# Expert numbers one block ahead, sends ahead of the last root, and late roots on ScalarE and VectorE in a decoder layer

**Trace summary.** The page is one execution under the profiler, slowest core; times in us unless marked ns, Lnnn a source line. Parts: engine busy times, 40 slices in busy tenths (PEclk is TensorE's granted clock), DMA queues, the critical chain, the costliest instruction groups (busy, mean ns, idle before and its releaser), DMA issues.

```text
span 708.4 us, 25720 instructions
## 1 busy us (share of the span) xinstructions
PE 650.2 (92%) x10344; PEld 554.4 (78%) x10344; DVE 535.6 (76%) x1391; ACT 412.6 (58%) x974; POOL 321.7 (45%) x330
## 2 busy tenths in 40 slices
PE   6999999997999999999999999999599999999960
PEld 3777777776988989999999899978467777777740
DVE  7899999966788788888788998865464444777973
ACT  3677776643665666666666656655445555556630
POOL 4457666526233333331222237774047304772772
PEclk9999999998999999999999999999899999999995
DMA  8222121001300000000000001110612432331322
GB/s 259 84 64 64 44 63 44 3 3 45 93 18 25 24 10 25 25 9 10 11 10 10 3 10 35 36 36 27 167 54 83 117 107 66 88 108 46 90 75 59
DMA packets 52098, 38.10 MB, mean 54 GB/s; under 512 B 3984, under 2 KB 48528, under 8 KB 51984
## 3 DMA queue, kind: packets, MB, share of 16 engines
q1 hardware_dynamic: 47888, 28.07, 13.8%
q0 software_dynamic: 4096, 8.40, 4.1%
HBM read 19.94 MB, written 16.52 MB: 51 GB/s over the span
## 4 chain that ended last, share of the span: by engine, by line
PE 73%; DVE 13%; POOL 4%; issue 3%; ACT 3%; DMA 2%; POOLq 0%; ACTq 0%; DVEq 0%
PE banks L1001 5%; PE banks L1158 5%; PE banks L1028 5%; PE banks L170 4%; PE banks L1003 4%; PE banks L1002 4%; PE banks L226 4%; PE banks L1049 4%; PE banks L1038 3%; POOL ff_back L1685 3%; PE banks L147 3%; PE banks L1160 3%; PE banks L1159 3%; DVE ca_top L1274 2%; DVE ca_prob L1278 2%
## 5 line engine op out<-in xcount | busy, mean ns | idle before, releaser
L1661 POOL TENSOR_TENSOR ca_prob<-ca_prob,ca_rsum 128x1024 f32<-128x1024 f32 x32 | 60.9, 1903 | 163.9 <-DVE ca_rsum L1286 163.8
L1390 DVE TENSOR_TENSOR ff_hidden<-ff_gated,banks 128x256 f32<-128x256 f32 x110 | 46.2, 420 | 63.0 <-ACT ff_gated L1599 62.3
L1685 POOL DMA_INDIRECT ff_back<-y_sorted,rt_pos x64 | 61.3, 958 | 69.0 <-DMA y_sorted<-ff_rows 50.4
L322 POOL TENSOR_TENSOR sa_prob<-sa_logit,sa_top 128x512 f32<-128x512 f32 x64 | 65.4, 1043 | 58.0 <-DVE sa_top L270 58.0
L561 POOL DMA_INDIRECT x_sorted<-act,rt_pos x64 | 62.2, 972 | 47.3 <-DVE rt_pos L546 29.3
L1001 PE MATMUL banks<-ca_t_hi,ca_wqk 128*128 128x256 f32 x256 | 77.7, 303 | 2.9 <-issue 2.0
L1599 ACT ACTIVATE ff_gated<-banks 128x256 f32<-128x256 f32 x110 | 42.2, 384 | 55.6 <-PE banks L1160 55.4
L1003 PE MATMUL banks<-ca_t_lo,ca_wqk 128*128 128x256 f32 x256 | 73.4, 287 | 0.0
L1002 PE MATMUL banks<-ca_t_hi,ca_wqk 128*128 128x256 f32 x256 | 73.3, 286 | 0.0
L1536 ACT ACTIVATE ca_o<-banks 128x512 fp32r<-128x512 f32 x64 | 34.8, 596 | 51.0 <-PE banks L1049 51.0
L1158 PE MATMUL banks<-w_hi,ca_t_hi 128*128 (+1 forms) x110 | 54.5, 495 | 5.9 <-DVE ff_hidden L1390 2.8
(11 more groups left out here) (215 smaller groups left out, 1965.4 us busy)
## 6 DMA issues: line engine op xcount, KB each, us to landing
x_sorted<-zeros SPq DMA_DIRECT2D x9, 512.0 KB, 3.0
ff_rows<-x_sorted SPq DMA_DIRECT2D x8, 512.0 KB, 5.9
y_sorted<-ff_rows SPq DMA_DIRECT2D x8, 512.0 KB, 3.3
ca_cn<-in_ctx SPq DMA_DIRECT2D x16, 128.0 KB, 2.1
ca_w_raw<-in_L_ffn_We SPq DMA_DIRECT2D x16, 128.0 KB, 2.2
w<-in_L_ffn_We SPq DMA_DIRECT2D x2, 512.0 KB, 5.2
x_sorted<-act,rt_pos POOLq DMA_INDIRECT x64, 2.3
ff_back<-y_sorted,rt_pos POOLq DMA_INDIRECT x64, 2.6
```

Source lines behind the costliest of these rows:

```text
L322: nc.gpsimd.tensor_tensor(heads(prob[:, i % 2, part]), heads(logit[:, i % 2, part]), over_keys(top[:, i % 2, hs]), ALU.subtract).then_inc( ...
L1390: nc.vector.tensor_tensor(hidden[:, n % 2, :], gated[:, n % 2, :], ps_u[n % 2][:, FF:2 * FF], ALU.mult).then_inc(f["mul"], 1)
L1661: nc.gpsimd.tensor_tensor(heads(prob[:, p, :]), heads(prob[:, p, :]), over_keys(rsum[:, p, :]), ALU.mult).then_inc(s["norm"], 1)
L1685: nc.gpsimd.indirect_dma_start(back[half][:, kth, t, :], None, h["y"], bass.IndirectOffsetOnAxis(h["pos"][:, kth, t:t + 1], 0)).then_inc(h ...
```

**Timings so far.**

- median of 3 runs: 707.39 us (706.99 to 708.1)
- the profiled execution: 710.11 us, span 708.4 us
- mean granted TensorE clock: 0.972
- busy: TensorE (PE): 650.2 us (92%)
- busy: VectorE (DVE): 535.6 us (76%)
- busy: ScalarE (ACT): 412.6 us (58%)
- busy: GpSimd (POOL): 321.7 us (45%)
- chain that ended last: PE 73%, DVE 13%, POOL 4%, issue 3%, ACT 3%, DMA 2%

**Task.**

```python
def _layernorm(x, axis=-1, eps=1e-05):
    m = jnp.mean(x, axis=axis, keepdims=True)
    v = jnp.var(x, axis=axis, keepdims=True)
    return (x - m) / jnp.sqrt(v + eps)

def _L0_ffn_ref(x, Wg, Ws1, Ws3, Ws2, We1, We3, We2):
    N_SHARED, TOP_K = (1, 2)
    xf = x.reshape(-1, d)                      # 4096 tokens of 128
    gates = jax.nn.sigmoid(xf @ Wg)            # 8 experts
    vals, idx = jax.lax.top_k(gates, TOP_K)
    vals = vals / vals.sum(axis=-1, keepdims=True)
    w = jnp.zeros((T, E), x.dtype).at[jnp.arange(T)[:, None], idx].add(vals)
    shared = jax.nn.silu(xf @ Ws1) * (xf @ Ws3) @ Ws2
    h = jax.nn.silu(jnp.einsum('td,edf->tef', xf, We1)) * jnp.einsum('td,edf->tef', xf, We3)
    routed = jnp.einsum('tef,efd,te->td', h, We2, w)
    out = (shared + routed) / (N_SHARED + TOP_K)

x = _layernorm(x + attn(x, ...))               # 16 heads of 8, causal, ALiBi
x = _layernorm(x + xattn(x, ctx_1024, ...))    # 16 heads of 64
x = _layernorm(x + ffn(x, ...))
```

**Modification.** The register of a routed block is loaded one block ahead, behind the `up` of the block before. The last sends of the first half are all issued before the root `y_scale(15)`. Of the last norm's rstd only the first ten tiles are still computed on GpSimd (add, then power); the other 22 come in three groups instead of five, with a square root on ScalarE, and on VectorE a reciprocal and one Newton step (`z_root`). The normalisation of tiles 10 to 31 moves behind the last block.

```diff
-    LAST = [range(0, FRONT), range(FRONT, SPLIT[0]), range(18, 23), range(23, 28), range(28, 31), range(31, 32)]
+    LAST = [range(0, FRONT), range(FRONT, 23), range(23, 29), range(29, 32)]
...
-    X3_AT = [FRONT + ROUTED + 2 + t for t in range(FRONT)] + [FRONT + ROUTED + 14 + t for t in range(SPLIT[0] - FRONT)]
-    X3_AT += [FRONT + ROUTED + 23 + t for t in range(5)] + [ROUTED_AT[31] + 1] * 5 + [ROUTED_AT[31] + 3] * 4
+    X3_AT = [FRONT + ROUTED + 2 + t for t in range(FRONT)] + [N + 2 + t // 3 for t in range(13)]
+    X3_AT += [N + 7] * 3 + [N + 8] * 3 + [N + 10] * 3
...
-            e = {}
+            e = {0: expert(0)}
             for n in range(N + 2):
                 if n < N:
-                    e[n] = expert(n)
                     up(n, e[n])
+                if n + 1 < N:
+                    e[n + 1] = expert(n + 1)
                 drain(n)
...
+            def z_root(n):
+                ts = slice(LAST[n].start, LAST[n].stop)
+                dve.wait_ge(f["root"], n)
+                root, check = z_rstd[:, ts], z_check[:, ts]
+                nc.vector.reciprocal(root, root).then_inc(f["newton"], 1)
+                dve.wait_ge(f["newton"], 4 * n - 3)
+                nc.vector.tensor_tensor(check, root, root, ALU.mult).then_inc(f["newton"], 1)
+                dve.wait_ge(f["newton"], 4 * n - 2)
+                nc.vector.scalar_tensor_tensor(out=check, in0=z_moments[:, ts, 1], scalar=EPS, in1=check, op0=ALU.add,
+                                               op1=ALU.mult).then_inc(f["newton"], 1)
+                dve.wait_ge(f["newton"], 4 * n - 1)
+                nc.vector.tensor_scalar(check, check, -0.5, 1.5, ALU.mult, ALU.add).then_inc(f["newton"], 1)
+                dve.wait_ge(f["newton"], 4 * n)
+                nc.vector.tensor_tensor(root, root, check, ALU.mult).then_inc(f["rstd"], 1)
+
             def x3(t):
-                dve.wait_ge(f["rstd"], [t in ts for ts in LAST].index(True) + 1)
+                group = [t in ts for ts in LAST].index(True)
+                if group and t == LAST[group].start:
+                    z_root(group)
+                dve.wait_ge(f["rstd"], group + 1)
...
+            actv.preload_act_table(ACT.Sqrt)
+            for ts in LAST[1:]:
+                actv.wait_ge(f["var"], ts.stop)
+                nc.scalar.activation(z_rstd[:, ts.start:ts.stop], z_moments[:, ts.start:ts.stop, 1], ACT.Sqrt,
+                                     bias=eps[:, 0:1]).then_inc(f["root"], 1)
...
             y_scale(14)
-            send(0, SENDS[-1], SENDS[-1] + 7)
+            send(0, SENDS[-1], 2 * SPLIT[0])
             y_scale(15)
-            send(0, SENDS[-1] + 7, 2 * SPLIT[0])
...
-            z_scale(0)
+            z_scale()
             pool.wait_ge(halves[1]["y_out"], 16 * len(CHUNKS[1]))
             for t in range(SPLIT[1]):
                 bring_back(1, t)
-                if t in (6, 9, 12):
-                    z_scale((6, 9, 12).index(t) + 1)
-            z_scale(4)
-            z_scale(5)
```

More of the change, by code:

```diff
@@ L786, in lasting_memory @@
     m.update({"z_stats": sb("ff_z_stats", [P, PAIRS, 6]), "z_moments": sb("ff_z_moments", [P, PAIRS, 2]),
-              "z_rstd": sb("ff_z_rstd", [P, PAIRS]), "first_total": sb("ff_first_total", [P, D])})
+              "z_rstd": sb("ff_z_rstd", [P, PAIRS]), "z_check": sb("ff_z_check", [P, PAIRS]), "first_total": sb("ff_first_total", [P, D])})
     return m
@@ L805, in cross_and_experts @@
         "v", "prob", "pt", "o_hilo", "t_hi", "t_lo", "top", "rsum", "yt", "x2t", "y_stats", "moments", "y_rstd", "w_raw"))
-    gated, hidden, ht, z_stats, z_moments, z_rstd = (m[n] for n in ("gated", "hidden", "ht", "z_stats", "z_moments", "z_rstd"))
+    gated, hidden, ht, z_stats, z_moments, z_rstd, z_check = (m[n] for n in (
+        "gated", "hidden", "ht", "z_stats", "z_moments", "z_rstd", "z_check"))
     back = fm["back"]
@@ L815, in cross_and_experts @@
     f = {n: sem("ff_" + n) for n in ("up", "silu", "mul", "h_ps", "ht", "down", "y", "xt_ps", "hi", "lo", "part", "sum", "st",
-                                     "var", "eps", "rstd", "x3", "stored")}
+                                     "var", "eps", "rstd", "root", "newton", "x3", "stored")}
     x_in = [[sem(f"ff_x_in{n}_{c}") for c in range(len(CHUNKS[n]))] for n in range(2)]
@@ L1686, in bring_back, with z_scale @@
                                                  bass.IndirectOffsetOnAxis(h["pos"][:, kth, t:t + 1], 0)).then_inc(h["back"][t // 2], 16)
-            def z_scale(n):
-                ts = slice(LAST[n].start, LAST[n].stop)
+            def z_scale():
+                ts = slice(LAST[0].start, LAST[0].stop)
                 pool.wait_ge(f["var"], ts.stop)
-                nc.gpsimd.tensor_tensor(z_rstd[:, ts], z_moments[:, ts, 1], eps[:, 0:len(LAST[n])], ALU.add).then_inc(f["eps"], 1)
-                pool.wait_ge(f["eps"], n + 1)
-                nc.gpsimd.tensor_tensor(z_rstd[:, ts], z_rstd[:, ts], power[:, 0:len(LAST[n])], ALU.pow).then_inc(f["rstd"], 1)
+                nc.gpsimd.tensor_tensor(z_rstd[:, ts], z_moments[:, ts, 1], eps[:, 0:len(LAST[0])], ALU.add).then_inc(f["eps"], 1)
+                pool.wait_ge(f["eps"], 1)
+                nc.gpsimd.tensor_tensor(z_rstd[:, ts], z_rstd[:, ts], power[:, 0:len(LAST[0])], ALU.pow).then_inc(f["rstd"], 1)
             const["pool"](pool)
```

**Estimate beforehand.** The prediction took the thread of blocks on TensorE to bound all three changed places. Gains of 6.3 + 12 + 1, about 19 us, gave 688 us, between 683 and 695, faster with 0.95.

**Effect.** The kernel now needs 2.9% less time.

The changed kernel takes 687.39 us (686.09 to 688.02), against 707.39 us before: a ratio of 0.9714, 95% interval 0.9697 to 0.9731, 20 us or 2.9% faster.

What follows compares the result with a forecast made beforehand.

Steps and rivals of the forecast that it cites:

- The sends, predicted at 6.3 us: Last root of the cross attention: issuing the two remaining sends before it closes TensorE's 6.26 us wait for the first sorted rows.
- The loads, predicted at 12 us: Routed blocks on TensorE: loading the expert number one block ahead removes idle time before each block's first matmul, 12 us.
- the load stands behind three issued matmuls, which cover it: TensorE's queue in routed blocks: loaded one block ahead, the 302 ns tensor load is hidden by matmuls already issued.
- upper bound of 17 us: Most the earlier loads could gain: 68 routed blocks times 0.25 us; about half expected where VectorE also adds routed tiles.
- The late roots, predicted at 1 us: Second half's 28 gathers end 5.7 us sooner without roots; VectorE's normalisations and roots after the last block leave 1 us.
- The way to slower, 712 us: Load still stalls the sequencer, sort loses the sends' gain, VectorE's tail costs 5 us more than gathers gain; slower: 0.03.

**Why the prediction was right, and where its terms were not.**

The main cause: the change took three separate costs off one thread, and each came through to the end. Made alone, the sends ahead of the last root gained 6.9 us, the load one block ahead 6.3 us, and the late roots away from GpSimd 6.6 us, each known to about 2.5 us; together 19.8 us, and the whole change 20.0 us (707.39 to 687.39 us). The prediction had 688 us from a sum of 6.3 us for the sends, 12 us for the loads and 1 us for the roots. The first term was right. The other two were not, and that the total came so close is luck: their errors of about 6 us, one each way, cancelled.

**The sends, predicted at 6.3 us: mechanism right, size right within the noise.** GpSimd waited 6.63 us for the variance of the last root with two sends still behind it, and TensorE then 6.26 us for the rows. With the sends first the wait is gone, and the block that meets the first sorted rows takes 1.94 us from multiply to multiply instead of 9.36 us. That is 7.42 us; the 1.2 us beyond the wait, which the prediction left out, go with the clock. Before, TensorE's granted clock was 0.50, its lower level of 1.2 GHz, in the 4 us behind that idle time; after, without the idle time, it is 1.00 in the same stretch. The windows' columns are the stretch, its length, each engine's busy time, PEclk, DMA share and GB/s; before:

```profile
503.00:507.00 4.00, 4.00 (x18) 3.71 (x17) 1.09 (x4) 2.75 (x6) 0.00 (x0) 0.50 1.14 294
```

and after, from the first sorted rows on:

```profile
495.00:499.00 4.00, 3.40 (x25) 2.83 (x24) 2.21 (x7) 3.64 (x7) 0.00 (x0) 1.00 1.21 292
```

The wait itself varies. In the kernel with the load alone and in the one with the roots alone, where the last sends still stand behind the root, it was 5.13 and 5.25 us, again with a granted clock of 0.50 behind it, and the block took 8.23 and 8.35 us. So the sends are worth 6.3 to 7.4 us in these traces.

**The loads, predicted at 12 us: the term that was oversized.** The step that failed is "the load stands behind three issued matmuls, which cover it". They cover only a part. The wait for the load moved from the first matmul of a block to the first of its down projection, and a routed block went from 1.76 us to 1.675 us. In a block of after the next weight load comes 0.9 us behind the start of the load, and the three matmuls fill 0.7 us of that. With 76 of the 78 loads left out, and most rows so sent through another expert, a block takes 1.52 us and the kernel 675.75 us. So the price of a new register was about 0.24 us a block before and is about 0.16 us now. The prediction's upper bound of 17 us was thus right (69 blocks times 0.24 us are 16.6 us); the change took 6 to 6.5 us of it. Its 0.25 us a block came from 5.7 us of idle time ahead of 20 blocks. That came close to the price, but such idle time is no measure of it: nearly all of it is that of weight loads, which overlap the matmuls, and after it is 9.6 us at the new place while the blocks are shorter. The prediction also took off a part of the bound because VectorE adds routed tiles in the later blocks. That reason was wrong: without the loads those blocks too run at 1.52 us.

The Trainium skill (DMA: Bandwidth & Descriptors, "Latency and other measured facts") gives a tensor load a floor of about 600 ns. On TensorE's queue here the median is 302 ns, so the measurement decides. Even so, the load with the sequencer's register step and check behind it (151 and 18 ns) and the gaps between them is too long for the matmuls ahead of it.

**The late roots, predicted at 1 us: the part that was seen was sized right, and another was missed.** The prediction had the gathers end 5.7 us sooner without the roots between them, and a longer queue on VectorE give back all but 1 us. The gathers did end sooner (34.2 us from first to last instead of 39.9 us), and the last normalisation came only 0.93 us sooner behind the last block. Before, VectorE waited 6.1 us for gathers there; after, it waits for none and works almost without a break, so its own queue now sets the pace. What the prediction didn't look at is the time behind the last normalisation. It was 7.49 us, and is 2.55 us. Before, GpSimd's last instruction was the last root, and its queue needed another 7.6 us to drain before the program could end. Now GpSimd's last instruction is a gather 10 us ahead of the last normalisation, and the same drain is over before the last store. Two kernels show that it is this: with one memset of 0.10 us on GpSimd after the last normalisation the changed kernel takes 693.63 us and ends 8.0 us behind that normalisation; with the roots put back on GpSimd, behind unbroken gathers, it takes 694.08 us and ends 6.9 us behind it.

**The way to slower, 712 us:** the prediction saw three ways to lose: the load stalls the sequencer at its new place too, the sort eats the gain of the sends, and the longer tail on VectorE costs 5 us more than the gathers gain. The first came true in part, the others didn't. The second half's first send now starts 17.3 us behind the multiply of block 8, where it was 25.1 us, so the sort moved ahead together with the sends; and the VectorE tail cost no more than the gathers gained.

Left open: why GpSimd's drain takes 7.6 us, and which place in TensorE's queue would cover the load. No run here tells.

**What to carry to other kernels.**

Before sizing what a change does to the last microseconds, look at what comes behind the last useful instruction: which engine's queue closes the program, and what its last instruction was. A register load that is moved ahead in its own engine's queue is hidden only as far as that engine has issued work to run on; here three matmuls hid about a third of it (0.24 us down to 0.16 us a block). Read the idle time ahead of the instruction that now follows it, and price it by the time from block to block. Where a sum is right, measure each term alone: here two errors of about 6 us hid each other.

**What was not expected of the hardware.**

- GpSimd's drain at the end of the program ended 7.6 us behind its last instruction in every kernel here, for three kinds of it: a power of one column (700.53 to 708.1 us), a gather (673.05 to 680.6 us) or a memset of 0.10 us (682.41 to 690.0 us). The drain on the same line lasts 0.75 us on TensorE, 0.33 to 0.41 us on ScalarE, 0.39 to 0.91 us on VectorE and 13 ns on SyncE. The Trainium skill (VectorE: DVE Perf Modes, "The DRAIN you can't avoid") tells of drains of about 12 ns on all five engines, which the runtime puts around a kernel. The drains here belong to the program's own closing line; SyncE's is of that length, GpSimd's is not.
- On VectorE the reciprocal and the Newton step of a group, five dependent instructions, take 1.0 to 1.1 us for 3 to 13 columns (681.86 to 682.83 us for 3). GpSimd's power grows with the columns, 0.55 us for one, 1.32 us for six and 2.46 us for 13.
